# Statistics of the third norm formed at every choice inside the loop, instead of once behind it

## The chip, the cores and the metric

The kernel runs on one core of one Trainium2 chip. The metric is device time in microseconds (us) of one execution; smaller is better. Three runs of the kernel before gave 369.09, 369.75 and 369.84 us, median 369.75 us.

## The reference, cut to what matters

Four images of 32 channels and 28 x 28 positions pass through four residual blocks. The second block is a data dependent loop of 33 steps, and the third starts with a norm over channels of the second's result:

```python
x = x + _L0_conv_ref(_ln_c(x), ...)                 # block 1: adder convolutions
t = _to_tokens(x)
t = t + _L0_ffn_ref(_ln_t(t), ...)                  # block 2: the loop below
x = _from_tokens(t, x)
x = x + _L1_conv_ref(_ln_c(x), ...)                 # block 3: quantised 3x3 convolutions
t = _to_tokens(x)
t = t + _L1_ffn_ref(_ln_t(t), ...)                  # block 4: spectral filters
...
def step(h, p):                                     # 33 times
    op = jnp.argmax(h[0, 0, :NOPS])                 # the choice: one token's row
    ...                                             # attention, if the mask of op says so
    h = jnp.where(p['am'][op], y, h)
    z = jax.nn.relu(h @ p['w1'][op] + p['b1'][op]) @ p['w2'][op] + p['b2'][op]
    h = jnp.where(p['fm'][op], z, h)                # feed-forward, if its mask says so
```

`_ln_c` subtracts the mean over the 32 channels and divides by the root of the variance plus 1e-6.

## The kernel before

All activations lie as 128 partitions (4 images x 32 channels) by T = 784 positions in fp32. Most steps work on two halves of 392 positions (HT), one PSUM bank each; the statistics work on quarters of 196 (QU). Each of the five engine programs (SyncE `sp`, GpSimd `g`, ScalarE `a`, VectorE `v`, TensorE `t`) is written out by hand in its own block, and they meet only at semaphores. The order of instructions on an engine is the order in the text.

**The norms.** A norm (`norm`, lines 339, 531 and 947 for the three engines) is a relay: TensorE multiplies both halves by CEN (identity minus the mean matrix), which gives the centred values in PSUM; ScalarE squares them into SQ; VectorE copies them into XC; TensorE sums the squares over the channels (`vsel`, four quarters into PSUM bank 2); ScalarE takes the root into SDC (line 347); VectorE forms the reciprocal RSC (543); TensorE spreads it over the channels (`spread`, line 941); VectorE multiplies XC by it (548). `keep_warm(n)` (932) issues n matmuls of 128 x 196 whose result nobody reads. In the trace one fp32 matmul is two records. All matmuls carry line 930, the line of the helper `mm`.

**The loop.** Steps in which no mask is set are skipped: `active_steps` (73) unrolls two steps and puts the rest into loops. A choice is made so: TensorE transposes the token's row (`token_row`, 1040) and signals `row_done`; VectorE takes the argmax and the next active step (`decide`, 779), writes a code into KINT and signals `decided`. Then every engine loads the code into a register (TensorE at 1047 and 1202) and branches on it: bit 0 means attention (TensorE's test is line 1055), bit 1 the feed-forward layers (1180). SyncE issues the weights' DMAs (W4R for attention, W1R and W2S for the layers). With these inputs three choices are made: after choice 0 the layers run, after choice 1 attention and the layers, after choice 2 the loop ends (every engine branches past its remaining code at line 84). I call the first stretch step 0 and the second step 1.

After each choice VectorE also sums X = X1 + H over all 784 positions (`residual`, 792), before it knows whether the loop goes on; the sum is signalled as `x2_ready`, for which TensorE waits at the head of each layer or attention (1060, 1183) and behind the loop (1208). `past` (606) and `look_ahead` (595) prepare the table of next active steps for the following choice; they stand at the head of VectorE's `step`.

**Behind the loop** TensorE runs `norm(2, X)`, VectorE quantises the scaled result (lines 888, 889, 895) into XQP, and TensorE convolves it: 9 taps per half, the first six of half 0 need only half 0 of the input. Then the second convolution, `norm(3)` and the spectral filters follow.

**The lines the prediction steps through:** 794 residual, 597 to 603 look-ahead, 608 and 610 past, 783 to 789 decide, 345 Square, 347 root, 539 copy, 543 reciprocal, 548 scaling, 465 and 484 ScalarE's own switches of function table.

Of the kernel before, what the change touches and what calls it, by code (L numbers as in the profile page):

```python
# [33 lines left out]
WARM = dict(inputs=6, means=4, squares=2, deviations=4, choice=8, weights=8, exponentials=2, sums=2, copies=11, evictions=3, shifts=4, relus=4, values=1, projections=2)  # L34
# [61 lines left out]
def build(nc, x, par, con, ws1, wa1c, wa1r, ws2, wa2c, wa2r, amt, fmt, fwa, fwb, aw,  # L96
          cw1, cw2, phe, pho, mpp, mpm, mu, out):
    with ExitStack() as ctx:
# [105 lines left out]
        def by_image(src, n, c0=0, w=None):  # L204
# [5 lines left out]
            "cen_ready ln_mean ln_cent ln_sq ln_var ln_sd ln_rs ln_bc ln_out con_mean con_head "  # L210
# [127 lines left out]
        def _(a):  # L338
            def norm(k, eps):
# [71 lines left out]

# [8 lines left out]
            def step(c):  # L420
# [55 lines left out]
                n = a.snap(chosen, min_val=1, max_val=NB)  # L476
                a.wait_ge(s["decided"], n + 1)
# [7 lines left out]
            norm(2, "eps6")  # L485
# [6 lines left out]
            norm(3, "eps5")  # L492
# [14 lines left out]
        def _(v):  # L507
# [23 lines left out]
            def norm(k, src, dst, between=None, after=None):  # L531
# [14 lines left out]
                for h in range(2):  # L546
                    v.wait_ge(s["ln_bc"], 2 * k + h + 1)
                    v.tensor_tensor(dst(h), half(XC, h), bank(h), ALU.mult).then_inc(s["ln_out"], 1)
# [46 lines left out]
            def look_ahead():  # L595

                v.tensor_tensor(lk, b4, PREV[0:1, :].unsqueeze(2).to_broadcast([1, NOPS, NB]), ALU.is_lt)
                v.drain()
                v.tensor_tensor(lk, lk, kt, ALU.mult)
                v.drain()  # L600
                v.tensor_reduce(NEXT[0:1, :], lk, AX.X, ALU.max)
                v.drain()
                v.tensor_tensor(NEXT[0:1, :], NEXT[0:1, :], con_("opw", NOPS, 1), ALU.add)
                v.drain()
# [165 lines left out]
            look_ahead()  # L770
# [25 lines left out]
            decide(1)  # L796
            v.wait_ge(s["ffn_h"], 1)
            residual()
# [7 lines left out]
            def step(c):  # L806

                past()
                look_ahead()
# [65 lines left out]
                decide(n + 1)  # L875
                v.wait_ge(s["ffn_h"], v.snap(nf, min_val=0, max_val=NB) * 2 + 1)
                residual()
# [6 lines left out]
            norm(2, X, lambda h: half(XN, h))  # L884
# [7 lines left out]
            for h in range(2):  # L892
                v.wait_ge(s["ln_out"], 4 + h + 1)
                hold(half(XN, h), QS[:, 4:5], -128.0, 127.0, half(SD, h))
                v.tensor_scalar(rows(XQP, h, 1, 1), grid(half(SD, h)), -MAGIC, None, ALU.add).then_inc(s["q_xin"], 1)
            for h in range(2):
# [14 lines left out]
            norm(3, X1, lambda h: URV[:, 1023 - h * HT:1023 - (h + 1) * HT:-1], None, summed)  # L911
# [16 lines left out]
        def _(t):  # L928
# [111 lines left out]
            def token_row():  # L1040
# [360 lines left out]
```

## Time and profile before

| | |
|---|---|
| median of 3 runs | 369.75 us |
| the profiled execution, whole | 370.56 us |
| its span, first to last instruction | 368.8 us |
| TensorE busy with matmuls | 349.0 us (95%) |
| TensorE loading weights (beside them) | 214.6 us |
| VectorE busy | 221.7 us (60%) |
| ScalarE busy | 177.0 us (48%) |
| mean granted TensorE clock | 0.991 of full |

The profile is of one execution. Times in its rows are microseconds from the start of the span. PE is TensorE's matmuls, PEld its weight loads, DVE is VectorE, ACT ScalarE; a q behind an engine (PEldq) marks its instruction sequencer, which works through waits, register operations and branches.

### The profile page before, as it was taken

How to read it: one execution, taken by the hardware profiler on the slowest of the kernel's cores; microseconds unless marked ns; L12 is line 12 of the kernel's file. 1: busy time of each engine (PE TensorE's matmuls, PEld its weight loads, DVE VectorE, ACT ScalarE, POOL GpSimd, SP SyncE). 2: the span in 40 equal slices, each digit the busy share in tenths (PEclk: the TensorE clock that was granted, in tenths of full speed). 3: DMA queues.
4: the chain of work that ended last, by engine and by line, in shares of the span. 5: the costliest groups of instructions: out<-in, count | busy, mean ns of one | idle time of the engine just before them, and what ended most of it. 6: DMA issues, size and time to landing. Idle time of an engine off the chain costs nothing.

```text
span 368.8 us, 11416 instructions
## 1 busy us (share of the span) xinstructions
PE 349.0 (95%) x5069; PEld 214.6 (58%) x5069; DVE 221.7 (60%) x329; ACT 177.0 (48%) x174; POOL 19.9 (5%) x40
## 2 busy tenths in 40 slices
PE   8899999999999998899999998778999999999996
PEld 6535547753333335764653344454677777788884
DVE  1779999999999996674937775265411111111112
ACT  2871897878887952144837776213111111111111
POOL 3481000000000002000000000000000000000000
PEclk9999999999999999999989999899999999999999
DMA  5718200000000006300000000000140000000001
GB/s 169 221 21 277 77 2 2 2 2 2 3 2 2 2 0 235 129 5 17 1 2 2 4 0 2 6 0 0 34 102 4 4 4 4 2 4 4 4 4 45
DMA packets 10192, 12.86 MB, mean 35 GB/s; under 512 B 4102, under 2 KB 8984, under 8 KB 10136
## 3 DMA queue, kind: packets, MB, share of 16 engines
q1 hardware_dynamic: 9160, 8.85, 7.9%
q0 software_dynamic: 832, 3.00, 2.5%
q8 instruction: 43, 0.70, 0.8%
q10 hardware_dynamic: 144, 0.20, 0.2%
q14 instruction: 13, 0.11, 0.1%
HBM read 10.44 MB, written 0.40 MB: 29 GB/s over the span
## 4 chain that ended last, share of the span: by engine, by line
PE 82%; DVE 5%; issue 3%; ACT 2%; DMA 2%; SPq 1%; DVEq 0%; ACTq 0%
PE PS L930 82%; DVE RSC L543 1%; DMA W1R<-in_fwa 1%; DMA W4R<-in_aw 1%; DVE pool_ L872 1%; DVE TMP L732 1%; DVE pool_ L760 1%; DVE pool_ L584 1%; ACT pool_ L455 0%; ACT SDC L347 0%; ACT H1P L378 0%; DVE X L775 0%; DVE TMP L773 0%; SPq L256 0%; ACT VT L437 0%
## 5 line engine op out<-in xcount | busy, mean ns | idle before, releaser
L930 PE MATMUL PS<-pool_,CON 128*32 128x392 f32 (+2 forms) x1320 | 110.2, 493 | 0.6 <-DVE pool_ L760 0.4
L405 ACT ACTIVATE pool_<-TMP,WA 128x3136 f32<-128x3136 f32 x27 | 78.1, 2927 | 12.2 <-PE PS L930 11.4
L930 PEld LDWEIGHTS PS<-pool_,CON 128*32 128x32 f32 (+1 forms) x1320 | 49.5, 110 | 59.2 <-issue 46.4
L760 DVE TENSOR_SCALAR pool_<-TMP,WA 128x3136 f32<-128x3136 f32 x45 | 81.4, 1852 | 0.2
L918 DVE COPY pool_<-PS 128x392 f32<-128x392 f32 x32 | 18.1, 567 | 82.5 <-PE PS L930 82.5
L503 ACT ACTIVATE pool_<-PS 128x392 f32<-128x392 f32 x32 | 15.9, 497 | 83.3 <-PE PS L930 83.3
L930 PE MATMUL PS<-pool_,WS 128*32 128x392 f32 (+3 forms) x1024 | 46.6, 333 | 0.0
L930 PE MATMUL PS<-HE,WS 128*32 128x392 f32 (+3 forms) x1024 | 46.5, 333 | 0.1
L930 PEld LDWEIGHTS PS<-pool_,WS 128*32 128x32 f32 x1024 | 36.4, 110 | 10.6 <-issue 2.7
L930 PEld LDWEIGHTS PS<-HE,WS 128*32 128x32 f32 x1024 | 36.0, 111 | 11.2 <-issue 3.0
L930 PE MATMUL PS<-CON 128*128 128x196 f32 (+1 forms) x202 | 39.0, 338 | 1.0 <-DVE QZ L576 0.5
L930 PEld LDWEIGHTS PS<-CON 128*128 128x128 f32 x202 | 33.8, 193 | 9.2 <-issue 5.4
L455 ACT ACTIVATE pool_<-PS 112x896 f32<-112x896 f32 (+1 forms) x28 | 21.5, 821 | 6.6 <-PE PS L930 6.6
L844 DVE TENSOR_TENSOR pool_<-pool_ 112x1792 f32<-112x1792 f32 (+1 forms) x9 | 16.3, 1810 | 5.8 <-ACT pool_ L455 5.7
L930 PE MATMUL PS<-QZ,Y 32*112 32x448 f32 (+1 forms) x112 | 16.0, 560 | 0.3 <-ACT pool_ L455 0.3
L824 DVE CUSTOM_DVE_ANT_0 pool_<-PS,pool_ 112x392 f32<-112x392 f32 x28 | 13.8, 562 | 2.2 <-ACT pool_ L434 2.2
L930 PE MATMUL PS<-pool_,ASEG 128*32 128x49 f32 (+2 forms) x512 | 14.9, 248 | 0.1
L930 PE MATMUL PS<-Y,QZ 32*112 32x392 f32 x56 | 13.9, 529 | 0.0
L930 PE MATMUL PS<-pool_,QZ 32*112 32x392 f32 x56 | 12.3, 513 | 0.3 <-ACT pool_ L434 0.3
L434 ACT ACTIVATE pool_<-PS 112x784 f32<-112x784 f32 x14 | 11.3, 822 | 2.6 <-PE PS L930 1.7
L930 PE MATMUL PS<-pool_,VT 112*32 112x448 f32 (+1 forms) x112 | 12.0, 502 | 0.0
L930 PEld LDWEIGHTS PS<-QZ,Y 32*112 32x112 f32 x112 | 5.8, 177 | 9.5 <-issue 6.3
(222 smaller groups left out, 299.5 us busy)
## 6 DMA issues: line engine op xcount, KB each, us to landing
pool_<-in_pho SPq DMA_DIRECT2D x1, 3144.0 KB, 11.9
HE<-in_phe SPq DMA_DIRECT2D x1, 3136.0 KB, 11.9
QZ<-CW SPq DMA_DIRECT2D x12, 98.0 KB, 2.3
CW<-in_cw POOLq DMA_DIRECT2D x2, 576.0 KB, 4.7
CON<-in_con POOLq DMA_DIRECT2D x1, 732.5 KB, 6.0
out_y<-Y SPq DMA_DIRECT2D x1, 392.0 KB, 2.4
CQ<-in_ws SPq DMA_DIRECT2D x16, 9.0 KB
MPP<-in_mpp POOLq DMA_DIRECT2D x1, 256.0 KB, 3.0
```

The source lines that it names most:

```text
L405: a.activation(RING[:, g % RG, :, :].rearrange("p b (r c) -> p b r c", r=SIDE), window(n // CQ), ACT.Abs, bias=WA2[:, n:n + 1], scale=-1.0 ...
L434: a.activation(RISE[0:QT, j % 2, 2 * p:2 * p + 2, :], PS[0:QT, 4 + 2 * p:6 + 2 * p, 0:HT], ACT.Relu).then_inc(s["rise_out"], 1)
L455: a.activation(PT[0:QT, st % PR, 2 * pair:2 * pair + 2, 0:QC[ch]], PS[0:QT, 2 * (u % 3):2 * (u % 3) + 2, 0:QC[ch]], ACT.Exp, scale=SCALE). ...
L503: a.activation(UEV[:, u % 8, :], bank(u % 6), ACT.Copy).then_inc(s["uev_act"], 1)
L543: v.reciprocal(RSC[:, :], SDC[:, :]).then_inc(s["ln_rs"], 1)
L584: v.tensor_scalar(RING[:, g % RG, :, :], Y1R[:, :, :], WA1[:, g:g + 1], None, ALU.max).then_inc(s["dve_unit"], 1)
L732: v.tensor_copy(inner(0, 1, 4)[64 * c:64 * c + 64], PS[64:128, 0:4, 0:HT].rearrange("p b (r c) -> p b r c", r=HROWS)).then_inc(s["y2_ready ...
L760: v.tensor_scalar(RING[:, g % RG, :, :].rearrange("p b (r c) -> p b r c", r=SIDE), window(n // CQ), WA2[:, n:n + 1], None, ALU.max).then_i ...
L824: v.tensor_tensor_reduce(RISE[0:QT, j % 2, b, :], PS[0:QT, b, 0:HT], RISE[0:QT, j % 2, b, :], 1.0, -3.4e38, ALU.add, ALU.max, TOPS[0:QT, j ...
L844: v.tensor_tensor(ACC[0:QT, :, 0:w], PT[0:QT, (st - 1) % PR, :, 0:w] if i == 1 else ACC[0:QT, :, 0:w], PT[0:QT, st % PR, :, 0:w], ALU.add) ...
L918: v.tensor_copy(UEV[:, u % 8, :], bank(u % 6)).then_inc(s["uev_dve"], 1)
L930: return t.matmul(out_, lhsT, rhs, start=start, stop=stop, skip_group_check=True)
```

## The change

- **TensorE.** `token_row` becomes `choose(m, whole)`: after the row's transposition it centres X1 + H in PSUM banks 4 and 5 by four matmuls (CEN times X1 and CEN times H, accumulated), issues 2 warming matmuls in place of 8, then sums the squares (four `vsel` matmuls), each pair of which waits for ScalarE. Only behind these stand the wait for `decided` and the load of the code. Behind the loop `norm(2, X)` is replaced by the two spreads and 4 warming matmuls. The waits at the head of attention and layers are for `sx_rs` (the reciprocal) in place of `x2_ready`. At the head of a step 3 warming matmuls stand in place of 8, ahead of the projections 1 in place of 2, and ahead of the layers 3 new ones.
- **ScalarE.** At each choice: a switch to the root's table, two Squares, one root, ahead of its wait for `decided`.
- **VectorE.** At each choice: `decide`, `past`, one fused operation (`later`) for the first two of `look_ahead`, two copies of centred halves into XC, the rest of `look_ahead` (`first`), the reciprocal. All of it stands ahead of the load of the code. `residual` is no longer called in the loop, but once, behind the second half of the first quantised input. Behind the loop only `scaled` remains of the norm.
- The last norm takes counter number 2 instead of 3.

```diff
-WARM = dict(inputs=6, means=4, squares=2, deviations=4, choice=8, weights=8, exponentials=2, sums=2, copies=11, evictions=3, shifts=4, relus=4, values=1, projections=2)
+WARM = dict(inputs=6, means=4, squares=2, deviations=4, choice=2, weights=3, layers=3, scaled=4, exponentials=2, sums=2, copies=11, evictions=3, shifts=4, relus=4, values=1, projections=1)
...
 @block.scalar
+            def choose(m):
+                a.activation(WSM[:, 44:45], con_("eps6", 1), ACT.Sqrt)
+                for h in range(2):
+                    a.wait_ge(s["sx_cent"], m * 2 + (h + 1))
+                    a.activation(half(SQ, h), bank(4 + h), ACT.Square).then_inc(s["sx_sq"], 1)
+                a.wait_ge(s["sx_var"], m + 1)
+                a.activation(SDC[:, :], bank(2, QU), ACT.Sqrt, bias=con_("eps6", 1)).then_inc(s["sx_sd"], 1)
...
             norm(1, "eps5")
-
+            choose(0)
             a.wait_ge(s["decided"], 1)
...
+                choose(n)
                 a.wait_ge(s["decided"], n + 1)
...
             a.activation(WSM[:, 44:45], con_("eps6", 1), ACT.Sqrt)
-            norm(2, "eps6")
...
 @block.vector
+            def scaled(k, dst):
+
+                for h in range(2):
+                    v.wait_ge(s["ln_bc"], 2 * k + h + 1)
+                    v.tensor_tensor(dst(h), half(XC, h), bank(h), ALU.mult).then_inc(s["ln_out"], 1)
...
-            def look_ahead():
-
-                v.tensor_tensor(lk, b4, PREV[0:1, :].unsqueeze(2).to_broadcast([1, NOPS, NB]), ALU.is_lt)
+            def later():
+
+                v.scalar_tensor_tensor(lk, b4, PREV[0:1, :], kt, ALU.is_lt, ALU.mult)
                 v.drain()
-                v.tensor_tensor(lk, lk, kt, ALU.mult)
-                v.drain()
+
+            def first():
+
                 v.tensor_reduce(NEXT[0:1, :], lk, AX.X, ALU.max)
                 v.drain()
                 v.tensor_tensor(NEXT[0:1, :], NEXT[0:1, :], con_("opw", NOPS, 1), ALU.add)
...
-            decide(1)
-            v.wait_ge(s["ffn_h"], 1)
-            residual()
+            def choose(m):
+
+                decide(m + 1)
+                past()
+                later()
+                for h in range(2):
+                    v.wait_ge(s["sx_sq"], m * 2 + (h + 1))
+                    v.tensor_copy(half(XC, h), bank(4 + h))
+                first()
+                v.wait_ge(s["sx_sd"], m + 1)
+                v.reciprocal(RSC[:, :], SDC[:, :]).then_inc(s["sx_rs"], 1)
+
+            choose(0)
...
             def step(c):
 
-                past()
-                look_ahead()
...
-                decide(n + 1)
-                v.wait_ge(s["ffn_h"], v.snap(nf, min_val=0, max_val=NB) * 2 + 1)
-                residual()
+                choose(n)
...
-            norm(2, X, lambda h: half(XN, h))
+            scaled(2, lambda h: half(XN, h))
...
                 v.tensor_scalar(rows(XQP, h, 1, 1), grid(half(SD, h)), -MAGIC, None, ALU.add).then_inc(s["q_xin"], 1)
+            residual()
...
 @block.tensor
-            def token_row():
+            def choose(m, whole):
+
                 mm(PS[0:1, 6, 0:32], H[:, 0:1], con_("ident", 32)).then_inc(s["row_done"], 1)
+                for h in range(2):
+                    mm(bank(4 + h), CEN[:, :], half(X1, h), True, False)
+                    if h:
+                        whole()
+                    mm(bank(4 + h), CEN[:, :], half(H, h), False, True).then_inc(s["sx_cent"], 1)
                 keep_warm(WARM["choice"])
-
-            token_row()
+                for q in range(4):
+                    if q % 2 == 0:
+                        t.wait_ge(s["sx_sq"], m * 2 + (q // 2 + 1))
+                    last = mm(PS[32 * q:32 * q + 32, 2, 0:QU], con_("vsel", C), quarter(SQ, q))
+                last.then_inc(s["sx_var"], 1)
+
+            choose(0, lambda: t.wait_ge(s["ln_out"], 4))
             t.wait_ge(s["decided"], 1)
...
-                    t.wait_ge(s["x2_ready"], n)
+                    t.wait_ge(s["sx_rs"], n)
...
+                    keep_warm(WARM["layers"])
                     t.wait_ge(s["ffn_wa"], k * 16 + 16)
-                    t.wait_ge(s["x2_ready"], n)
+                    t.wait_ge(s["sx_rs"], n)
...
-                token_row()
-                n = t.snap(chosen, min_val=1, max_val=NB)
+                n, f = t.snap(chosen, min_val=1, max_val=NB), t.snap(nf, min_val=0, max_val=NB)
+                choose(n, lambda: t.wait_ge(s["ffn_h"], f * 2 + 1))
                 t.wait_ge(s["decided"], n + 1)
...
             n = t.snap(chosen, min_val=1, max_val=NB + 1)
-            t.wait_ge(s["x2_ready"], n)
-            norm(2, X)
+            t.wait_ge(s["sx_rs"], n)
+            for h in range(2):
+                spread(h, 0).then_inc(s["ln_bc"], 1)
+            keep_warm(WARM["scaled"])
             t.wait_ge(s["cq_done"], 2)
...
                     t.wait_ge(s["ln_out"], 6)
+                    t.wait_ge(s["x2_ready"], 1)
```

## Rows read from the trace of the kernel before

**Rows 1.** Page, part 4: the chain that ended last, by engine.
```profile
PE 82%; DVE 5%; issue 3%; ACT 2%; DMA 2%; SPq 1%; DVEq 0%; ACTq 0%
```
**Rows 2.** Timeline, third choice to first convolution: start, duration, engine, line, operation, operands.
```profile
229.62 0.22 PE L930 MATMUL PS<-CON,H 128*1 128x32 f32 x2
...
229.89 0.59 ACT L474 ACTIVATE H<-PS,B2C 128x392 f32<-128x392 f32 x1 [0.52 <-PE PS L930]
...
230.70 0.14 DVE L789 CAST KINT<-KMAX 1x1 int32<-1x1 f32 x1
...
231.02 0.98 DVE L794 TENSOR_TENSOR X<-X,H 128x784 f32<-128x784 f32 x1 [0.19 <-issue]
231.84 1.28 ACT L484 ACT_TABLE_LOAD   x1 [1.37 <-DVE KINT L789]
...
235.45 2.48 PE L930 MATMUL PS<-X,CEN 128*128 128x392 f32 x4 [2.75 <-issue]
...
240.33 1.38 DVE L543 RECIPROCAL RSC<-SDC 128x196 f32<-128x196 f32 x1 [1.27 <-ACT SDC L347]
...
241.76 1.59 PE L930 MATMUL PS<-RSC,CON 128*128 128x196 f32 x8 [0.44 <-DVE RSC L543]
...
245.24 3.25 PE L930 MATMUL PS<-H1P,CQ 128*128 128x392 bf16 x18 [1.89 <-DVE H1P L895]
```
**Rows 3.** TensorE's sequencer by source line: ns min/median/max, first and last start.
```profile
L1047 PEldq TENSOR_LOAD <-KINT x1: 491/491/491, 150.5 to 150.5; - x1
...
L1055 PEldq COMPARE_BRANCH  x2: 68/1948/3828, 152.1 to 163.2; - x2
...
L84 PEldq COMPARE_BRANCH  x1: 3678/3678/3678, 231.6 to 231.6; - x1
...
L1192 PEldq EVENT_SEMAPHORE  x2: 2000/2006/2011, 156.6 to 225.8; - x2
```
**Rows 4.** Timeline from norm 1 to the second choice.
```profile
143.34 0.50 ACT L345 ACTIVATE TMP<-PS 128x392 f32<-128x392 f32 x1 [1.71 <-PE PS L930]
...
143.94 0.57 DVE L539 COPY TMP<-PS 128x392 f32<-128x392 f32 x1 [0.60 <-ACT TMP L345]
...
144.91 0.54 PE L930 MATMUL PS<-TMP,CON 128*32 128x196 f32 x8
...
145.52 0.42 ACT L347 ACTIVATE SDC<-PS,CON 128x196 f32<-128x196 f32 x1 [0.67 <-PE PS L930]
...
148.99 0.22 PE L930 MATMUL PS<-CON,H 128*1 128x32 f32 x2
149.14 5.68 PE L930 MATMUL PS<-CON 128*128 128x196 f32 x32
...
154.43 0.79 DVE L601 TENSOR_REDUCE NEXT<-LOOK 1x19 f32<-1x627 f32 x1
...
156.47 1.60 PE L930 MATMUL PS<-H,W1R 32*128 32x392 f32 x16 [1.65 <-DMA W1R<-in_fwa]
...
160.47 0.22 PE L930 MATMUL PS<-CON,H 128*1 128x32 f32 x2
```
**Rows 5.** Chain of waits in order: start, duration, what.
```profile
152.41 3.13 DMA W1R<-in_fwa
...
163.93 3.08 DMA W4R<-in_aw
```
**Rows 6.** Timeline of the first convolution: VectorE's gap, and two centring matmuls at full clock.
```profile
247.71 0.42 DVE L888 TENSOR_SCALAR TMP<-TMP,QS 128x392 f32<-128x392 f32 x1 [1.49 <-ACT TMP L490]
...
248.33 1.48 PE L930 MATMUL PS<-X,CEN 128*128 128x392 f32 x4
```
**Rows 7.** A fused operation of the shape of `later`, by source line.
```profile
L762 DVE SCALAR_TENSOR_TENSOR KEYT<-KEYT,H x1: 792/792/792, 134.2 to 134.2; 1x627 f32<-1x627 f32 x1
```
**Rows 8.** Timeline, head of the layers in step 1.
```profile
225.62 1.60 PE L930 MATMUL PS<-H,W1R 32*128 32x392 f32 x16 [0.39 <-issue]
```
**Rows 9.** Busy time of one stretch: length, PE, PEld, DVE, ACT, POOL, granted clock, DMA.
```profile
236.40:238.00 1.60, 1.60 (x4) 0.96 (x3) 0.57 (x1) 0.54 (x2) 0.00 (x0) 0.50 0.00 0
```

More of the change, by code:

```diff
@@ L209, in build @@
             "sp_woke idle_src corr_in ws_rep x_low_in x_in par_in con_in wa1_in w_a_in sum_in mask_in ws2_in cw_in strip_in mst_in "
-            "cen_ready ln_mean ln_cent ln_sq ln_var ln_sd ln_rs ln_bc ln_out con_mean con_head "
+            "cen_ready sx_cent sx_sq sx_var sx_sd sx_rs ln_mean ln_cent ln_sq ln_var ln_sd ln_rs ln_bc ln_out con_mean con_head "
             "bn_sd bn_ready bn_chain pads zeroed c1_done y1_ready y1_dve ring_free dve_unit act_unit adder_done "
@@ L491, in _ @@
                                  scale=QS[:, 8 + i:9 + i]).then_inc(s["cv_relu"], 1)
-            norm(3, "eps5")
+            norm(2, "eps5")
             a.wait_ge(s["ut_done"], 1)
@@ L529, in batch_norms, with norm @@
                 v.tensor_tensor(BN[:, 10:12], BN[:, 14:16], par_("be", 0, 2), ALU.add).then_inc(s["bn_ready"], 1)
-            def norm(k, src, dst, between=None, after=None):
+            def scaled(k, dst):
+                for h in range(2):
+                    v.wait_ge(s["ln_bc"], 2 * k + h + 1)
+                    v.tensor_tensor(dst(h), half(XC, h), bank(h), ALU.mult).then_inc(s["ln_out"], 1)
+            def norm(k, src, dst, between=None, after=None, to=None):
                 for h in range(2):
@@ L545, in norm @@
                     after()
-                for h in range(2):
-                    v.wait_ge(s["ln_bc"], 2 * k + h + 1)
-                    v.tensor_tensor(dst(h), half(XC, h), bank(h), ALU.mult).then_inc(s["ln_out"], 1)
+                scaled(to or k, dst)
             nw = 0
@@ L794, in residual @@
                 v.tensor_tensor(X[:, :], X1[:, :], H[:, :], ALU.add).then_inc(s["x2_ready"], 1)
-            decide(1)
-            v.wait_ge(s["ffn_h"], 1)
-            residual()
+            def choose(m):
+                decide(m + 1)
+                past()
+                later()
+                for h in range(2):
+                    v.wait_ge(s["sx_sq"], m * 2 + (h + 1))
+                    v.tensor_copy(half(XC, h), bank(4 + h))
+                first()
+                v.wait_ge(s["sx_sd"], m + 1)
+                v.reciprocal(RSC[:, :], SDC[:, :]).then_inc(s["sx_rs"], 1)
+            choose(0)
             code = v.alloc_register("v_code"); na = v.alloc_register("v_na"); nf = v.alloc_register("v_nf")
@@ L910, in _ @@
             v.wait_ge(s["zeroed"], 5)
-            norm(3, X1, lambda h: URV[:, 1023 - h * HT:1023 - (h + 1) * HT:-1], None, summed)
+            norm(2, X1, lambda h: URV[:, 1023 - h * HT:1023 - (h + 1) * HT:-1], None, summed, 3)
             v.wait_ge(s["ut_done"], 2)
@@ L1219, in _ @@
                     t.wait_ge(s["ln_out"], 6)
+                    t.wait_ge(s["x2_ready"], 1)
                     for h in range(2):
                         mm(bank(h), CEN[:, :], half(X, h), True, False)
-            norm(3, X, "x3_ready", RS)
+            norm(2, X, "x3_ready", RS)
             def direct(a2):
```

1 line of the change is left out of this document (removed).

## The prediction

> **What bounds the kernel now.** I read the chain that ended last first: TensorE makes up 82% of it [rows 1]. The change touches only places where the chain leaves dense matmul work, so I read the timeline there. The largest is the end of the loop [rows 2]: the third choice's row is transposed at 229.62, the choice is in KINT at 230.84 (230.70 + 0.14), yet TensorE's first centring matmul starts at 235.45, after 2.75 us in which it waited for nothing that the profile shows. Then root and reciprocal follow, the spread starts at 241.76 and the convolution at 245.24. So 15.6 us lie between row and convolution, and the change wants to lay the statistics beside the choice.
>
> The 2.75 us are not a wait for X: the residual sum ended at 232.00 [rows 2]. They are TensorE's sequencer, which shows one taken branch over the rest of the loop of 3.68 us from 231.6 [rows 3]. It ends at 235.3, just ahead of the matmul. The same sequencer shows a second such branch, at line 1055 in step 0, where attention is jumped over: 3.83 us from 152.1, so to 155.95; not taken, in step 1, it costs 0.07 [rows 3]. The first layer's matmuls start at 156.47 [rows 4], while W1R had landed at 155.54 (152.41 + 3.13) [rows 5]. So in step 0 too the jump, not the weights, released TensorE, although the releaser printed behind the matmul is the DMA. These two jumps decide my forecast.
>
> How far ahead of its matmuls does the sequencer run? In step 0 it loaded the code at 150.5 and began the branch at 152.1 [rows 3], while 16 warming matmuls ran until 154.82 (149.14 + 5.68) [rows 4]: far ahead. But a wait holds it: line 1192 stands in its own record for 2.0 us until the hidden layer is there [rows 3].
>
> **The change part by part.** I count from a row matmul's start, r (148.99, 160.47, 229.62) [rows 2, 4].
>
> *The new relay.* The centring starts at r + 0.15 (149.14 against 148.99) [rows 4]. Two matmuls cost 1.48 at full clock [rows 6], so with about 0.2 for the way out the halves are ready at r + 1.8 and r + 3.3. ScalarE, in choices 1 and 2, is free at r + 0.86 (229.89 + 0.59), reloads the root's table in 1.28 [rows 2] and a dummy operation of 0.2, my estimate, so at r + 2.4; a Square takes 0.50 [rows 4]: ends r + 2.9 and r + 3.8. TensorE meanwhile ends centring at r + 3.1 and two warming matmuls (5.68 / 16 = 0.36 each) at r + 3.85; the sums over channels take 0.6 until the root starts (144.91 to 145.52), the root 0.42 [rows 4]: r + 4.9. VectorE has decided at r + 1.22 [rows 2]. `past` is two one-element casts (0.4, taken from KINT's 0.14 each plus drains), `later` 0.79 [rows 7]: r + 2.6. Copies of 0.57 each [rows 4] follow the Squares: r + 3.5 and r + 4.4. `first` costs 0.79 [rows 4] and an addition of 19 elements (0.15, as the casts, by estimate) with two drains of 0.08, to r + 5.55; the reciprocal 1.38 [rows 2]. VectorE's queue, not the root, sets `sx_rs`: **r + 6.9**.
>
> *The end of the loop.* `sx_rs` comes at 236.55. But TensorE can load the code, and so begin its jump, only behind the waits for the Squares: r + 3.82 = 233.44, where it was 230.84. The branch slides by 2.6, from 231.6 to 234.2, and ends at 237.9. The spread starts at 238.05 (235.45 + 2.6) instead of 241.76: **gain 3.7**. The reciprocal has 1.5 us of slack below it. Behind the spread things are as before: 3.48 us to the convolution [rows 2]; the 4 new warming matmuls (1.45 behind a spread of 1.59) end at 3.05, and cost nothing at full clock.
>
> *Step 0.* The same slide hits the other jump: the code is loaded at about 152.9 (148.99 + 3.82 + 0.1) instead of 150.5, **+2.4**. The jump ends at 158.35, when the weights (155.54) and `sx_rs` (155.9) are long there. Behind the jump stand the 3 new warming matmuls, in order ahead of the layers: **+1.1**. Their cover, the weights' flight, is then gone. The layers start at 156.47 + 3.5 = 159.97.
>
> *Attention.* No jump is taken. W4R lands at 167.01 (163.93 + 3.08) [rows 5]; `sx_rs` comes at 160.47 + 6.9 = 167.4. **+0.4**, between 0 and 0.8. VectorE and ScalarE (root to 165.4, then its load and a table of 1.28) are back before the first projections.
>
> *Layers in step 1.* They start at 225.62, released by H [rows 8]; 3 warming matmuls stand ahead: **+1.1**.
>
> *The residual sum* (0.98) [rows 2] goes into VectorE's gap of 1.49 before 247.71 [rows 6], from 246.22 to 247.20, ahead of the centring at 248.33: nothing. Without that gap it would cost 0.98. In the loop its removal frees VectorE, which is refilled. No DMA moves: SyncE waits only for `decided`, and `row_done` stays ahead of everything new.
>
> Sum at full clock: -3.7 + 2.4 + 1.1 + 0.4 + 1.1 = **+1.3**.
>
> *The clock.* After the idle 2.75 us TensorE was granted half clock (0.50) [rows 9], 1.2 in place of 2.4 GHz, and the two centring matmuls took 2.48 [rows 2] against 1.48 [rows 6]. Now the gap before the spread is 3.9 us (234.1 to 238.05), and in step 0 TensorE has 1.1 us of work in the 5.4 us from 153.5 to 158.9. I expect a fall at both. Each takes 0 to 1.6: the 1.0 of those two matmuls and as much again for the rest of such a stretch, less what of it falls into a gap. At the end spread and warming matmuls (3.05 at full clock, 3.48 of cover) would outgrow their cover. I take 0.9 there and 0.6 in step 0: **+1.5**. The old fall is already inside the 3.7.
>
> Total +2.8 us. The profiled execution took 370.56 around a span of 368.8, and would take 373.4; it stands 0.8 over the median of 369.75, which gives **372.5**.
>
> A rule is to be weighed here. The two taken branches took 3.83 and 3.68 us and one fallen through 0.07 [rows 3]. The Trainium skill, "Advanced Engine Details and Errata", Control Flow Timing, prices a compare-and-branch at about 108 ns; at that price the slide would cost step 0 nothing and the sum would be negative. The same skill's "Runtime: NRT & Kernel Launch", Instruction fetch mechanics, says that a taken branch whose target is outside the pages held waits for a fetch by DMA, which speaks against this change. The durations measured here follow the second.
>
> **The rivals.** *The jumps become cheap, faster.* If the moved code makes both targets be at hand, a taken branch costs 0.1. Step 0 then starts when weights, `sx_rs` (155.9) and warming matmuls are through, about 156.3, so -0.2; the end starts the spread at 236.6, -5.2; with +0.4 and +1.1 this is -3.9: **365.9**. For it: a jump's price depends on where the code lies, which changes. Against: both jumps show nearly the same price. The same side would follow if the sequencer passed the Squares' waits; line 1192 speaks against that. The sum reaches zero with branches of 2.4 us (2.8 shared by two).
>
> *The clock holds, slower.* The warming matmuls suffice and neither gap draws a fall: **371.0**. Against: 2.75 us of gap drew one.
>
> *Falls in full, slower.* Both falls lie wholly on the path, and one more comes in attention, where 8 + 2 warming matmuls became 3 + 1: +1.3 + 3.2 + 0.5 gives **374.8**.
>
> *Balanced.* Slide and warming matmuls cost half of my terms (1.7 for 3.5 in step 0, 0.5 for 1.1 in step 1), for instance because fetching starts earlier than the branch; -3.7 + 1.7 + 0.4 + 0.5 + 0.9: **369.6**.
>
> **How the numbers follow.** Forecast 0.52; clock holds 0.15; falls in full 0.12; balanced 0.09; cheap jumps 0.12. What a measurement can tell from no change is about 0.2%, 0.74 us. Slower: the first three, 0.79, less 0.01: 0.78. Within: 0.09 and that 0.01: 0.10. Faster: 0.12. The range runs from 370.1, the clock holding and the slide cheaper by 0.9, to 374.8.
>
> **What would show it.** Step 0: TensorE's branch at line 1055's place starts near 154.5 and ends near 158.3, layers from 160.0. Step 1: first projection 6.9 after its row. The end: branch near r + 4.6, spread at r + 8.4, reciprocal ending before it. Granted clock 0.50 in stretches after both. It is wrong if a branch is short, if the code is loaded before the Squares are done, or if the first layers start within 1 us of where they were.

## The result and the profile after

The changed kernel took 374.67 us (median), the kernel before 369.69 us on the same chip: ratio 1.0132, 95% interval 1.0113 to 1.0152. Of its four executions three took 374.07, 374.58 and 374.76 us, and one took 512.64 us at a mean granted clock of 0.647, a slow state that the ratio leaves out. It is slower by 5.0 us (4.9 by the median of the three), 2.2 us more than forecast (372.5) and just inside the range. The profiled execution took 374.58 us around a span of 372.4 us, at a mean granted clock of 0.986 (before: 370.56, 368.8, 0.991).

First the page's part 4 of the changed kernel, the chain that ended last, by engine. Against [rows 1] the share of DVE (VectorE) grew from 5 to 8% and that of "issue" from 3 to 4%, and that of PE fell by two points. TensorE was busy with matmuls for 348.8 us, where it was 349.0: the new time is not more matmul work.

```profile
PE 80%; DVE 8%; issue 4%; ACT 2%; DVEq 1%; ACTq 0%
```

Next TensorE's and VectorE's timeline of the changed kernel, steps 0 and 1 (start, duration, engine, line, operation, operands, idle time before). Every matmul now carries line 951, the helper `mm`.

```profile
148.51 0.22 PE L951 MATMUL PS<-CON,H 128*1 128x32 f32 x2
...
153.71 1.38 DVE L820 RECIPROCAL RSC<-SDC 128x196 f32<-128x196 f32 x1
...
157.96 1.69 PE L951 MATMUL PS<-CON 128*128 128x196 f32 x6 [3.13 <-issue]
...
159.58 2.80 PE L951 MATMUL PS<-H,W1R 32*128 32x392 f32 x16
...
164.41 0.22 PE L951 MATMUL PS<-CON,H 128*1 128x32 f32 x2
...
171.14 0.35 PE L951 MATMUL PS<-CON 128*128 128x1 f32 x2 [0.46 <-DVE RSC L820]
...
229.21 0.93 PE L951 MATMUL PS<-CON 128*128 128x196 f32 x4
...
230.30 1.26 PE L951 MATMUL PS<-CON 128*128 128x196 f32 x6 [0.17 <-issue]
...
231.49 1.60 PE L951 MATMUL PS<-H,W1R 32*128 32x392 f32 x16
```

These lines answer to [rows 4] and [rows 8]. The layers of step 0 start 11.07 us behind their row (159.58 - 148.51), not 7.48; the reciprocal had ended at 155.09, so it is not what they waited for. The six records of warming matmuls stand ahead of the layers in both steps, and in step 0 the last of them and nearly all 16 records of the layers ran at half clock (1.2 GHz in place of 2.4), which made these 2.80 us for 1.60.

Then the end of the loop, in the timeline of the same kernel, which answers to [rows 2] and [rows 6]:

```profile
235.52 0.22 PE L951 MATMUL PS<-CON,H 128*1 128x32 f32 x2
...
240.72 1.38 DVE L820 RECIPROCAL RSC<-SDC 128x196 f32<-128x196 f32 x1
...
244.03 2.98 PE L951 MATMUL PS<-RSC,CON 128*128 128x196 f32 x8 [4.32 <-issue]
...
245.74 0.56 DVE L543 TENSOR_TENSOR XN<-TMP,PS 128x392 f32<-128x392 f32 x1 [3.64 <-PE PS L951]
...
248.89 3.25 PE L951 MATMUL PS<-H1P,CQ 128*128 128x392 bf16 x18 [0.30 <-DVE H1P L915]
...
249.78 0.97 DVE L808 TENSOR_TENSOR X<-X,H 128x784 f32<-128x784 f32 x1
251.37 0.42 DVE L908 TENSOR_SCALAR TMP<-TMP,QS 128x392 f32<-128x392 f32 x1 [0.61 <-ACT TMP L498]
```

The reciprocal is over at 242.10, and the spread starts only at 244.03, 8.51 us behind the row. What fills the time is again the sequencer. Its records for the two jumps, by source line (ns min/median/max, first and last start), which answer to [rows 3]:

```profile
L1087 PEldq COMPARE_BRANCH  x2: 68/1960/3852, 153.7 to 169.3; - x2
...
L84 PEldq COMPARE_BRANCH  x1: 3838/3838/3838, 240.0 to 240.0; - x1
```

They end at 157.6 and 243.9, each just ahead of the first matmul behind it. The one in step 0 starts 5.2 us behind its row, where it was 3.1 (152.1 - 148.99), and the one at the end 4.5, where it was 2.0. TensorE's windows over the stretches behind the two jumps (the window, its length, busy us of PE, PEld, DVE, ACT, POOL, SP with their counts, granted clock, DMA share, GB/s), which answer to [rows 9]:

```profile
158.70:162.00 3.30, 3.30 (x20) 1.65 (x18) 0.66 (x2) 0.71 (x2) 0.00 (x0) 0.50 0.00 0
244.00:247.30 3.30, 3.27 (x10) 3.28 (x11) 0.82 (x2) 0.00 (x0) 0.00 (x0) 0.50 0.03 7
```

The stretches from mark to mark, before and after (the marks are starts of matmuls in the two timelines):

| stretch | before | after | difference | forecast |
|---|---|---|---|---|
| row of choice 0 to layers of step 0 | 7.48 | 11.07 | +3.59 | +3.5 |
| layers of step 0 to row of choice 1 | 4.00 | 4.83 | +0.83 | +0.6 |
| row of choice 1 to first projection | 6.90 | 7.01 | +0.11 | +0.4 |
| first projection to layers of step 1 | 58.25 | 60.07 | +1.82 | +1.1 |
| those layers to row of choice 2 | 4.00 | 4.03 | +0.03 | 0 |
| row of choice 2 to spread | 12.14 | 8.51 | -3.63 | -3.7 |
| spread to first convolution | 3.48 | 4.86 | +1.38 | +0.9 |
| convolution to the end | 123.52 | 123.52 | 0.00 | 0 |
| sum | | | +4.13 | +2.8 |

### The profile page after: what moved, and what is told of

Read it like the earlier page. It is cut to its first block, busy times and chain, and to the rows that moved or that the text cites. A ratio compares the mean times of both kernels' runs of the same rounds, so it can differ in the third digit from the quotient of the medians.

```text
span 372.4 us, 11425 instructions
## 1 busy us (share of the span) xinstructions
PE 348.8 (94%) x5055; PEld 212.4 (57%) x5055; DVE 223.9 (60%) x335; ACT 181.6 (49%) x184; POOL 19.8 (5%) x40
## 4 chain that ended last, share of the span: by engine, by line
PE 80%; DVE 8%; issue 4%; ACT 2%; DVEq 1%; ACTq 0%
PE PS L951 80%; DVE pool_ L866 1%; DVE TMP L874 1%; DVE RSC L820 1%; DVE RSC L557 1%; DVE pool_ L894 1%; DVE TMP L745 1%; DVE pool_ L773 1%; DVE pool_ L596 1%; ACT pool_ L463 0%; DVEq L876 0%; DVEq L615 0%; ACT H1P L386 0%; DVE X L789 0%; DVE TMP L817 0%
## 5 line engine op out<-in xcount | busy, mean ns | idle before, releaser
L951 PE MATMUL PS<-CON 128*128 128x196 f32 (+1 forms) x152 | 31.2, 342 | 6.0 <-issue 4.7
L951 PEld LDWEIGHTS PS<-CON 128*128 128x128 f32 x152 | 25.9, 196 | 14.9 <-issue 10.2
L951 PE MATMUL PS<-RSC,CON 128*128 128x196 f32 x32 | 7.7, 394 | 6.4 <-issue 4.3
```

The lines of the kernel that those rows point to most:

```text
L951: return t.matmul(out_, lhsT, rhs, start=start, stop=stop, skip_group_check=True)
```

## The experiments

Two theories stood against each other. Mine: the wait for the Squares holds back TensorE's sequencer, so both taken branches slide; warming matmuls ahead of the layers and half clock add to that. The rival: the later readiness of the reciprocal, or the clock alone, makes the loss. A mark such as +8.51 is a start in us behind the row of the choice that belongs to it, in the profiled execution of that run. The runs below give these marks and the median with its ratio to the kernel before on the same chip.

**The changed kernel again**, as the base on the chip of three of the next runs: without warming matmuls, with the table load moved, and with nineteen more warming matmuls.

> The changed kernel again, unaltered, as the mark for the others of this chip: about 1.013 of the kernel before, 374.6 us. Row to row as in its first profile: 15.9 us from the first choice's row matmul to the second's, 71.1 to the third's, 13.4 from there to the first convolution.

374.28 us, ratio 1.0137 (1.0108 to 1.0166). Its marks are close to those of the table: layers of step 0 at +10.45, spread at +8.20, convolution 4.43 behind it. They come a little earlier because the same two branches took 3.55 and 3.58 us here, not 3.85 and 3.84: the length of such a branch is not fixed for one program.

**No warming matmuls ahead of the layers.**

```diff
-... layers=3, ...
+... layers=0, ...
```

> The 3 warming matmuls ahead of the layers are left out. If they stand on the path, as I hold (1.6 us in step 0 and 1.2 us in step 1), it comes out 2.4 to 2.8 us under the changed kernel, near 372.0. Rival: they hold up the clock for the layers or lie beside the weights' flight, then it gives at most 0.5 us, 374.1 or more.

374.90 us, 1.0143 (1.0118 to 1.0168): no gain in the time, although the rows show one in both steps: the layers of step 0 start at +9.09, and in step 1 the warming matmuls that close attention start 1.32 us ahead of the layers, where it was 2.28 (231.49 - 229.21). It is lost again at the end of the loop. In this kernel's PE timeline the spread is torn in two:

```profile
242.16 2.32 PE L951 MATMUL PS<-RSC,CON 128*128 128x196 f32 x6 [4.30 <-issue]
245.36 0.81 PE L951 MATMUL PS<-RSC,CON 128*128 128x196 f32 x2 [0.88 <-issue]
```

and the convolution comes 6.43 us behind the spread's start, not 4.86. TensorE stood at half clock for 10.2 us there (240.9 to 251.1), where the changed kernel stood for 3.4; the mean granted clock of the execution is 0.973 in place of 0.986. The DMA view of the same kernel from 242 to 243 shows a fetch of code (q8) begun under the spread, whose first matmul behind the hole runs 2.6 us after that fetch's start at 242.77 and 1.4 us after its end at 243.95, which is also how far the end of TensorE's taken branch lies behind the end of the fetch under it (1.3 us in step 0 and 1.4 at the end of the loop, in the changed kernel):

```profile
q8 instruction: 1, 0.02, 7.4%
```

I come back to that hole with v4 and v5.

**The same with padding**, `layers=0` and 36 `t.nop()` behind the first warming matmuls.

> The kernel without warming matmuls ahead of the layers (e1), with 36 empty instructions (t.nop) early in TensorE's program, where it waits for the input anyway. They put the code behind the loop back to the place it has in the changed kernel. If the 0.88 us that TensorE stood between two spread matmuls in e1 is a fetch of code at a place that the removed matmuls had shifted, it is gone, the half clock behind it is shorter (about 14 us in all in place of 21), and the 2.4 us appear that e1 did not show: 372.2. Rival: the missing warming matmuls themselves prolong the half clock, then as e1: 374.9.

373.96 us, 1.013 (1.0078 to 1.0181). The no-operations left nothing in the built program, which has 11,399 instructions like the one above, so this is a second run of it: layers at +9.60, the same hole in the spread (six records from 242.60, the rest from 245.50), convolution 6.12 behind the spread. It says nothing on padding; it confirms that the hole belongs to this program and not to one execution.

**ScalarE's table load for attention moved ahead of the two copies of the queries.** The trace of the changed kernel had shown something that I had not priced. Its ScalarE timeline:

```profile
174.32 0.50 ACT L435 ACTIVATE QZ<-PS 128x392 f32<-128x392 f32 x1 [0.16 <-PE PS L951]
174.84 1.28 ACT L436 ACT_TABLE_LOAD   x1
...
176.25 1.52 ACT L442 ACTIVATE pool_<-PS 112x784 f32<-112x784 f32 x2
```

In the kernel before, ScalarE had loaded that table well ahead of the queries:

```profile
162.66 1.28 ACT L427 ACT_TABLE_LOAD   x1 [1.34 <-DVE KINT L789]
...
171.19 1.54 ACT L434 ACTIVATE pool_<-PS 112x784 f32<-112x784 f32 x2 [0.34 <-PE PS L930]
```

Now the switch falls behind their evacuation, and the first relu starts 5.11 us behind TensorE's bridging matmuls (176.25 - 171.14), where it was 4.14 (171.19 - 167.05).

```diff
+                    a.activation(WSM[:, 44:45], con_("eps6", 1), ACT.Exp)
                     ...                       # the two copies into QT_
-                    a.activation(WSM[:, 44:45], con_("eps6", 1), ACT.Exp)
```

> ScalarE's dummy exponential is moved ahead of its two evacuations of the queries, so that the table is loaded before TensorE's projections instead of behind them. If the table load of 1.28 us behind the second evacuation is what delays the first relus (5.1 us from the bridge matmul, 4.1 before), attention gets shorter by 0.8 us: 373.8. Rival: the delay of attention comes from sx_rs or the fewer warming matmuls, then nothing moves: 374.6.

373.08 us, 1.0095 (1.0070 to 1.0119), 1.2 us under the changed kernel on the same chip; the two intervals overlap, so the rows have to carry it. The ScalarE timeline of this kernel:

```profile
169.61 1.28 ACT L433 ACT_TABLE_LOAD   x1 [0.48 <-issue]
...
175.29 1.54 ACT L442 ACTIVATE pool_<-PS 112x784 f32<-112x784 f32 x2 [0.43 <-PE PS L951]
```

The relu starts 10.83 us behind the row of choice 1; it was 11.84 (176.25 - 164.41). So the table costs 1.0 us there. This profiled execution stood at half clock for 6.8 us in attention (191.7 to 198.5) where the changed kernel's stood for 3.4, so its stretch of 60.22 from projections to layers does not show the gain.

**Nineteen more warming matmuls in the gaps**, to keep the clock up: 9 behind the sums of choice 0, 10 behind those of choice 2.

```diff
-            def choose(m, whole):
+            def choose(m, whole, extra=0):
...
                 last.then_inc(s["sx_var"], 1)
+                keep_warm(extra)
```

> 9 more warming matmuls behind the statistics of the first choice and 10 behind those of the third, enough to fill most of the time in which the sequencer stands in its taken branch; the branches themselves keep their start and length. If the half clock at the layers of step 0 and at the spread costs what I read (1.3 and 1.4 us), it comes out 2.7 us under the changed kernel, near 371.9, with no stretch at 0.50 at these two places, the layers 10.5 us behind the first row and the convolution 3.5 us behind the spread. Rival: the added matmuls delay the branch or the spread, then it is no faster than 374.6.

374.59 us, 1.0133 (1.0101 to 1.0165): no change. In step 0 the clock now held (the 16 records of the layers take 1.60 us again, and the row follows 4.04 us behind their start in place of 4.83). At the end it went the other way. The spread came at +10.63, 2.1 us later than in the changed kernel: the load of the code starts 0.9 us later behind its row (4.8, was 3.8), the branch 1.1 later (5.6, was 4.5), and the branch takes 1.1 us longer:

```profile
L84 PEldq COMPARE_BRANCH  x1: 4918/4918/4918, 240.8 to 240.8; - x1
```

Under this branch the trace has two fetches of code, at 241.27 and 242.33, where the others have one. That the 20 added records brought TensorE up to the end of a page of code, so that a fetch in order was just under way when it branched, is my reading; it was not tried by itself. The clock fell at the end all the same, for 6.8 us from 245.2, under the whole spread. So this run prices the clock in step 0 alone: 0.8 us behind the start of the layers, and 0.4 more on the three warming matmuls ahead of them, which took 1.6 us (159.58 - 157.96) at half clock and 1.2 (231.49 - 230.30) at full. That does not carry the loss in step 0, which is 4.4 us. What the clock costs at the end of the loop was not tried by an experiment.

**The slide alone**: the kernel before, with one more wait ahead of the load of the code, for the residual sum that VectorE makes anyway.

```diff
             t.wait_ge(s["decided"], 1)
+            t.wait_ge(s["x2_ready"], 1)
...
                 t.wait_ge(s["decided"], n + 1)
+                t.wait_ge(s["x2_ready"], n + 1)
```

> The kernel before, with one wait more: TensorE loads the code only when the residual sum of that choice is done, 1.1 us later than before. Nothing else is changed. If what stands ahead of the code's load is paid in full at each taken branch, the first layers and the first matmul behind the loop each start 1.1 us later: 371.6. Rival: the branches have cover (weights, X), then 369.4 as before.

372.10 us, 1.0080 (1.0050 to 1.0109): slower by 2.95 us with no arithmetic added. The layers of step 0 start at +8.69 (before +7.48). The branch at the loop's end starts 3.28 us behind its row, not 2.01, and the spread at +14.24 (before +12.14), the rest of it by a longer stretch of half clock. In attention this execution drew no fall of the clock (56.57 us from projections to layers for 58.25), which hides 1.7 us in its span. The branches of this kernel:

```profile
L1056 PEldq COMPARE_BRANCH  x2: 68/1956/3845, 152.6 to 164.7; - x2
...
L84 PEldq COMPARE_BRANCH  x1: 3763/3763/3763, 232.0 to 232.0; - x1
```

This shows the mechanism: a wait ahead of the code's load is paid again at each taken branch, 1.2 us in step 0 and 1.3 at the end by the branches' starts.

**The reciprocal earlier**: `first()` behind it instead of ahead.

```diff
-                first()
                 v.wait_ge(s["sx_sd"], m + 1)
                 v.reciprocal(RSC[:, :], SDC[:, :]).then_inc(s["sx_rs"], 1)
+                first()
```

> The changed kernel with the reciprocal ahead of the reduction and addition for the next choice, so sx_rs comes 0.65 to 0.85 us earlier. If the branch and not the reciprocal sets the spread, the spread stays at 8.2 to 8.5 us behind its row and the first layers stay where they are; only the projections (7.0 us behind their row) come 0.1 us earlier, held then by the weights: 374.2. Rival: VectorE's queue sets the end, then 0.7 us less there: 373.4.

374.50 us, 1.0125 (1.0097 to 1.0152): no change, and the layers of step 0 no earlier (+11.64). The spread starts at +7.97, half a us earlier, with a branch that took as much less:

```profile
L84 PEldq COMPARE_BRANCH  x1: 3303/3303/3303, 240.8 to 240.8; - x1
```

The reciprocal did come 0.5 us earlier (4.71 us behind the row, not 5.20), but it was over at 242.35 and the branch at 244.09, 0.1 us ahead of the spread. The changed kernel's own branch took 3.84 us in one execution and 3.58 in another, so the 3.30 here need not come from the edit. The rival that the reciprocal's readiness sets the pace falls.

**A split version (v2).** If the slide is the loss, the row's centring can stay at the choice and everything that makes TensorE wait must go behind the branch. The loop keeps four centring matmuls, the two Squares and the two copies; the sums, the root and the reciprocal stand behind the loop again, there are no warming matmuls ahead of the layers, 4 at the choice, 3 at the head of a step and 2 ahead of the projections (before 0, 8, 8 and 2), and the table load is moved as above. Ahead of layers and attention TensorE waits for VectorE's copies in place of the reciprocal.

```diff
-WARM = dict(... choice=2, weights=3, layers=3, ... projections=1)
+WARM = dict(... choice=4, weights=3, layers=0, ... projections=2)
...
 @block.tensor, choose
                 keep_warm(WARM["choice"])
-                for q in range(4):
-                    ...                       # waits for sx_sq, the four sums, sx_var
 @block.tensor, behind the loop
+            for q in range(4):
+                ...                           # the same, once
+            keep_warm(WARM["deviations"])
             for h in range(2):
                 spread(h, 0).then_inc(s["ln_bc"], 1)
```

> At each choice only centring, squares and copies, none of which TensorE's sequencer waits for; the sums over channels, root and reciprocal stand behind the loop, behind the taken branch. No warming matmuls ahead of the layers, 4 at the choice, 3 at the step's head, 2 ahead of the projections; the exponential's table is loaded ahead of the projections. If the slide of the two branches, the warming matmuls and the table are the costs, the first row is followed by the second after 11.5 us and this by the third after 69.2, as before, and the spread comes 8.4 us behind the third: 3.7 us under the kernel before, 365.7. Rival: clock or fetch of code take it back, 368.0 or more.

371.20 us, 1.0035 (1.0009 to 1.0061), far from the 365.7 that was expected. The layers of step 0 start where they did before (+7.38), but the row of choice 1 comes 4.87 us behind them, not 4.00, and the spread starts at +10.84. VectorE's sequencer at its own exit from the loop:

```profile
L84 DVEq COMPARE_BRANCH  x1: 63/63/63, 235.9 to 235.9; - x1
```

and the timeline behind it:

```profile
236.57 0.42 ACT L492 ACTIVATE SDC<-PS,CON 128x196 f32<-128x196 f32 x1 [0.88 <-PE PS L950]
...
239.47 1.38 DVE L902 RECIPROCAL RSC<-SDC 128x196 f32<-128x196 f32 x1 [4.29 <-issue]
...
240.90 1.59 PE L950 MATMUL PS<-RSC,CON 128*128 128x196 f32 x8 [2.88 <-DVE RSC L902]
```

The root is done at 236.99, yet VectorE starts the reciprocal only at 239.47, having waited for nothing that the profile shows since its own jump at 235.9: 3.5 us, although the branch's own record says 63 ns. VectorE has a dear exit too, and its copies and the look-ahead had delayed it. The 0.9 us in step 0 look the same: VectorE's branch over attention starts at 155.5, its first operation of the layers only at 157.65.

```profile
157.65 0.15 DVE L888 COPY B2C<-W1R 128x1 f32<-128x1 f32 x1 [3.98 <-issue]
```

**The copies out of the loop as well (v3)**, so that VectorE can jump at once: its `choose` is `decide` alone, `past`, `later` and `first` go back to the head of `step`, the copies behind the loop.

```diff
                 decide(m + 1)
-                past()
-                later()
-                for h in range(2):
-                    ...                       # copies into XC
-                first()
...
+            for h in range(2):                # behind the loop
+                v.wait_ge(s["sx_sq"], n * 2 + (h - 1))
+                v.tensor_copy(half(XC, h), bank(4 + h))
```

> As v2, but VectorE's queue at a choice is again only the choice, with past and the look-ahead (one operation less) at the step's head, and the copies of the centred halves stand behind the loop. So VectorE's own taken branch begins 4 us earlier than in v2, where it ended 2.9 us after the root. If that branch is what kept v2's spread at 10.8 us behind its row, the spread comes at 8.4 now, the second row at 11.5 behind the first: 3.7 us under the kernel before, 365.5. Rival: another wait takes its place (ScalarE's root, the fetch of code), then spread at 10 or later and 368 or more.

365.73 us, 0.9911 (0.9882 to 0.9939): 0.9% under the kernel before, and faster than both kernels. From the row (232.59) to the spread it takes 8.34 us, as the changed kernel does with everything done in the loop. Its timeline:

```profile
235.19 0.57 DVE L901 COPY TMP<-PS 128x392 f32<-128x392 f32 x1 [1.37 <-ACT TMP L342]
237.49 0.56 DVE L901 COPY TMP<-PS 128x392 f32<-128x392 f32 x1 [1.73 <-issue]
...
239.04 0.42 ACT L492 ACTIVATE SDC<-PS,CON 128x196 f32<-128x196 f32 x1 [0.81 <-PE PS L951]
239.49 1.38 DVE L903 RECIPROCAL RSC<-SDC 128x196 f32<-128x196 f32 x1 [1.44 <-ACT SDC L492]
...
240.93 1.59 PE L951 MATMUL PS<-RSC,CON 128*128 128x196 f32 x8 [0.43 <-DVE RSC L903]
...
244.41 3.25 PE L951 MATMUL PS<-H1P,CQ 128*128 128x392 bf16 x18 [0.56 <-DVE H1P L915]
```

The reciprocal follows the root at once: VectorE's jump is hidden. Its wait has not gone, it only lies elsewhere: the jump is at 234.5, the first copy follows 0.7 us later, and the second starts at 237.49, 1.3 us after its Square was done (236.18). Beside the 12.14 of before, the end of the loop is 3.8 us shorter, and step 0 has lost nothing (layers at +6.93).

> v3 unaltered on the same chip as v4, as its mark: ratio 0.991 to the kernel before, 365.7 us.

Again on another chip: 367.06 us, 0.9932 (0.9903 to 0.9961), spread at +8.74.

**v3 with `layers=3`**, to price the warming matmuls where nothing else hides them.

> v3 with the changed kernel's 3 warming matmuls ahead of the layers, and nothing else. If they stand on the path in both steps (1.1 us each at full clock), the first layers start 8.0 us behind their row in place of 6.9, layers in step 1 one us later: 367.8 against 365.7 for v3. Rival: in step 0 they lie under the weights' flight or keep the clock up for later stages, then 366.5 or less.

373.62 us, 1.0114 (1.0081 to 1.0146), 6.6 us over v3 on the same chip and far from both expectations. Step 0 pays 1.3 of it (layers at +8.45, v3 +7.15). Most of the rest is at the end: the spread comes at +12.65, v3 had +8.74. TensorE's branch there, and its timeline:

```profile
L84 PEldq COMPARE_BRANCH  x1: 3643/3643/3643, 231.6 to 231.6; - x1
```

```profile
232.45 1.49 PE L951 MATMUL PS<-CON 128*128 128x196 f32 x8
...
238.62 0.88 PE L951 MATMUL PS<-TMP,CON 128*32 128x196 f32 x8 [4.68 <-issue]
```

The branch is over at 235.2, and the sums behind it start 3.4 us later, with an idle time that waited for nothing the profile shows. The DMA view from 231 to 239 has two fetches of code, at 232.58 under the branch and at 235.94 behind it:

```profile
q8 instruction: 2, 0.03, 2.1%
```

So the jump seems to land close to the end of a page of code, and TensorE runs into the next one before it is there. That can be tried by moving the code.

**v4 with its code moved (v5)**: 16 one-column matmuls in the branch for attention of the third written copy of `step`, which is never executed with these inputs.

```diff
                     t.wait_ge(s["zeroed"], 4)
+                    for _ in range(16 if len(steps_written) == 3 else 0):
+                        bridge()
```

> v4 with 16 one-column matmuls written into the third copy of the step, inside attention, which is never executed with these inputs. They run nowhere and only move the code behind the loop by 64 weight loads and matmuls. If v4 lost 3.4 us because the target of TensorE's branch lay at the end of a fetched piece of code, so that the next piece had to be fetched before the sums over channels (at 238.6, 3.4 us behind the branch's end), that wait is gone, sums start at most 0.5 us behind the branch's end, and the half clock behind it too: 368.5 to 369.5. Rival: the warming matmuls ahead of the layers cause the loss themselves, then 373.6 as v4.

368.64 us, 0.9976 (0.9949 to 1.0002), on another chip than v4: 5.0 us less than v4, by code that is never run. TensorE's branch in this kernel, and its timeline:

```profile
L84 PEldq COMPARE_BRANCH  x1: 3363/3363/3363, 233.1 to 233.1; - x1
```

```profile
236.66 0.54 PE L951 MATMUL PS<-TMP,CON 128*32 128x196 f32 x8 [1.19 <-issue]
```

The branch ends at 236.5 and the sums start 0.2 us later. So the second wait is shown to be one of code placement: 3.4 us in v4, 0.2 here. The branch itself was 0.3 shorter, and most of the rest of the 5.0 goes with the half clock behind the wait, for 6.8 us from 237.6 in v4 and absent at this place in v5 (the sums took 0.88 us in v4 and 0.54 here). The second fetch is there in v5 too, at 237.27, but TensorE does not stand for it. Against v3 what is left is 0.44 to 0.66% (0.9976 over 0.9932 and over 0.9911), 1.6 to 2.4 us, which I put down to the three warming matmuls in two steps; the intervals of v5 and of the second run of v3 overlap.

## Why the prediction came out as it did

**Holds, by the rows and by an experiment.** The two taken branches bind, and the wait for the Squares makes them slide. The forecast had the branch of step 0 from 154.5 to 158.35 in a kernel whose row stood at 148.99; it ran from 153.7 to 157.6 with the row at 148.51. The spread was forecast at row + 8.43 and came at + 8.51. In step 0 the close agreement of the whole stretch (+3.59 for +3.5) is in part luck: the branch slid by 2.1 us, not 2.4, and the three warming matmuls behind it took 1.6, part of it at half clock, not 1.1. The slide alone, put into the kernel before, costs 2.95 us; the reciprocal, brought forward, gives nothing. The rival of cheap jumps is out: each took 3.84 and 3.85 us. By the Trainium skill, "Runtime: NRT & Kernel Launch", Instruction fetch mechanics, such a branch waits for a fetch of its target, and the traces agree: a q8 fetch stands under both (at 154.73 and 241.55). That fetch took 1.5 and 0.9 us; what fills the rest of each branch's 3.8 the traces do not show. The 108 ns for a compare-and-branch in the Trainium skill, "Advanced Engine Details and Errata", Control Flow Timing, come near only TensorE's branches not taken (0.07 to 0.09 us).

**Holds.** The residual sum is free: it lies at 249.78, and VectorE's next quantisation still finds 0.61 us of idle time of the 1.49 [rows 6]. The warming matmuls ahead of the layers cost in step 1 what was set, 1.0 (forecast 1.1).

**Wrong: the attention step.** It said that ScalarE's root, "its load and a table of 1.28" are back before the first projections. ScalarE did get back, but on the root's table, and the switch to attention's landed behind the evacuation of the queries, where the relus wait for it: +1.0 us, the largest missing term. On the other side I had +0.4 there for the reciprocal, which came out at 0.1. This step was about where an engine is free, and it should have been about which table it stands on.

**Mis-sized: the clock.** Falls behind both gaps were forecast and came (0.50 in both windows). I set 0.6 and 0.9; measured were 1.2 in step 0 (0.8 behind the start of the layers, 0.4 ahead of it) and 1.4 at the end. At the end the spread alone took 2.98 us at half clock for 1.59 [rows 2], and the warming matmuls behind it outgrew their cover, as the text had said that they would, by more than it had set.

**Missed, smaller.** I carried over the 0.8 us by which the profiled execution stood above the median. The changed kernel's profiled execution stands 0.1 below its own. And the time around the span is 2.2 us where it was 1.8, in this kernel and in those built on it; v2 to v5 have 1.8. What that 0.4 is stays open. From the profiled time of before, 370.56, the sum of +4.13, a start of the first row that was 0.48 earlier, and these 0.4 give the 374.6 that was measured.

**The rivals.** *Falls in full* had named 374.8, closer to the 374.67 than the forecast, but not for its reasons: it counted 3.2 us for the two falls, which cost 2.6, and 0.5 for one more fall in attention, which did not come (one of 3.4 us there, as before). What brings the time near its number is the table, the 0.4 around the span and the conversion to the median. *The clock holds* is out by the granted 0.50, *balanced* by the +3.59 in step 0.

**Not weighed: a wait for code behind a jump.** The forecast's first rival let the place of the code change the price of the jumps; nothing allowed for a wait behind one, and the changed kernel was spared: its spread runs through unbroken. With `layers=0` it was not, and of the 1.0 us in step 1 and 0.9 to 2.0 in step 0 that the edit saves by the rows the medians show nothing. That the hole in that spread is the next page of code is argued from its q8 fetch at 242.77 and from v4, where a wait with the same lag (238.62 - 235.94 = 2.7 us, there 245.36 - 242.77 = 2.6) was removed by moving code; it was not tried in that kernel.

The forecast's sign and the mechanism of the two branches stand, the attention step does not, and the distance of 2.2 us is made of the table (+1.0), the clock (+1.1), the time around the span (+0.4), the conversion to the median (+0.9), the smaller slide in step 0 (-0.3), the reciprocal in attention (-0.3), the first row's earlier start (-0.5) and small terms that were not looked into.

## What to carry to other kernels

In these kernels a taken branch behind a data dependent choice held TensorE for 3.3 to 4.1 us, with a fetch of code under it. Put nothing that waits ahead of the code's load and the branch (shown on TensorE by the slide alone, and on VectorE by v2 against v3), and put the work that should hide the fetch into the queue first, as v3 does with the centring; v3 took 0.7 to 0.9% less than the kernel before. When an operation that needs another function table is moved in front of a branch, ask which table the engine stands on for the first work behind it. After any change in the number of instructions, look for "issue" time behind a taken branch with a fetch of code under it before you believe that the edit was useless or good.

## What the runs showed of the hardware that I had not expected

- **A second fetch behind a taken branch.** TensorE stood 3.4 us, and the kernel lost 5.0, behind the jump in v4, with a second fetch of code at 235.94 in those 3.4 us, and 64 instructions never executed took the stall away (v5). The second fetch itself is in the changed kernel too, at 244.62, and in v5, at 237.27, both without a stall. The next fetch after it starts at 240.22 in v4 and only at 254.94 in v5, so v5 had more of the fetched code ahead of it. My reading is that it counts how much of the program lies between the jump's target and the end of its block. The Trainium skill, "Runtime: NRT & Kernel Launch", Instruction fetch mechanics, calls the crossing of such a block "mostly hidden"; in v4, right behind a taken branch, it is not, and the measurement decides.
- **The lengths of taken branches** of TensorE out of the loop spread from 3.30 to 4.09 us over these kernels, with one of 4.92 (two fetches under it). Two executions of one program differed by 0.3 to 0.5 us: 3.84 and 3.58 (the changed kernel), 3.86 and 3.36 (without warming matmuls ahead of the layers), 3.64 and 4.09 (v3). Differences of that size between single traces say nothing of an edit.
- **VectorE's exit** costs up to 3.5 us as well, but its branch's record shows 63 ns; the time stands only as idle "issue", ahead of the next operation in v2 and ahead of the second one in v3.
- **Half clock varies from execution to execution of one program.** Eleven executions of v3 took 364.86 to 369.72 us; of three of them, the one at a mean granted clock of 1.000 took 365.01, the one at 0.995 took 365.72 and the profiled one, with 13.7 us of half clock in attention, at 0.980, took 369.72. In these three the time falls as the granted clock rises, so a difference of under 1% between two single executions can be that alone.
